# Decoder layer with a mixture of experts: one expert per loop turn, one branch per expert, and the splits of the weights in another order

### What is the reference?

```python
def _L0_ffn_ref(x, Wg, bg, W1, b1, W2, b2):
    B, S, D, H, E = (8, 1024, 512, 2048, 16)
    ...
    cap = -(-n_tok // n_exp)
    score = jax.nn.softmax(xf @ Wg + bg, axis=-1)
    gate = jnp.max(score, axis=-1)
    idx = jnp.argmax(score, axis=-1)
    ...
    buf = jnp.zeros((n_exp, cap, d), x.dtype).at[idx, safe_pos].add(jnp.where(keep[:, None], xf, 0.0))
    h = jax.nn.relu(jnp.einsum('ecd,edh->ech', buf, W1) + b1[:, None, :])
    y = jnp.einsum('ech,ehd->ecd', h, W2) + b2[:, None, :]
    out = y[idx, safe_pos] * gate[:, None]
    out = jnp.where(keep[:, None], out, 0.0)
    return out.reshape(x.shape)
```

### Which lines change?

The loop of every engine holds one expert per turn. TensorE runs F0(e) always with both tiles, loads the expert's count once, and branches once over all that is left: F1, S0, F2, S1, F3, S2, T(e+1), S3(e). The gathered rows (XE, X2E) and the second bias (B2) have one buffer, and the first bias of all experts is loaded once. F signals after every second of its four blocks, and relu, split and S follow in halves. ScalarE and VectorE split the W1 quarter two ahead and the W2 quarter one ahead, behind the hidden values of the current quarter. A 17th gather and transposition run at the end.

```diff
@@ buffers
-    XE, X2E = (sb(n, [P, 2, ST, D], F32) for n in ("XE", "X2E"))
+    XE, X2E = (sb(n, [P, ST, D], F32) for n in ("XE", "X2E"))
...
-    B1, B2 = sb("B1", [P, 2, HE // P], F32), sb("B2", [P, 2, D], F32)
+    B1, B2 = sb("B1", [P, NE * HB], F32), sb("B2", [P, D], F32)
...
-    def pairs(eng, body):
-
-        for r in range(2):
-            body(r, r, 0, r == 0, False)
-        with eng.Fori(1, NE // 2 - 1) as g:
-            for r in range(2):
-                body(2 * g + r, r, g, False, False)
-        for r in range(2):
-            body(NE - 2 + r, r, NE // 2 - 1, False, r == 1)
@@ SyncE
+            def body(e):
                 for q in range(NQ):
-                    if q + 1 < NQ:
-                        load1(e, q + 1)
-                    elif not last:
-                        load1(e + 1, 0)
-                    if q == 0:
-                        biases(e, r)
-                        if first:
-                            sp.wait_ge(x_landed[0], 16 * ST)
-                    load2(e, q)
+                    load1(e + 1 + (q + 2) // NQ, (q + 2) % NQ)
+                    if q == 1:
+                        bias(e)
+                    load2(e + 1 + (q + 1) // NQ, (q + 1) % NQ)
...
+            with sp.Fori(1, NE - 2) as e:
+                body(e)
@@ GpSimd
+            def body(e):
+                gather_x3(e + 1)
+                write(e - 1)
+                gather_x2(e)
...
+            with pool.Fori(2, NE) as e:
+                gather_x3(e)
+                write(e - 1)
+                gather_x2(e)
+            gather_x3(NE)
+            write(NE - 1)
@@ ScalarE
+            def hidden(e, q):
+                n = NQ * e + q
+                for half in range(HALVES):
+                    act.wait_ge(h_done, HALVES * n + half + 1)
+                    wait(act, hlo, HALVES * (n - 1) + half + 1)
+                    for k in (2 * half, 2 * half + 1):
+                        col = e * HB + q * QC + k
+                        act.activation(HR[:, k, :], pH[:, q % 2, k, :], ACT.Relu,
+                                       bias=B1[:, col:col + 1] if isinstance(e, int) else
+                                       B1[:, bass.ds(col, 1)]).then_inc(relu, 1)
+                    act.wait_ge(relu, QC * n + 2 * half + 2)
+                    if half == 0:
+                        wait(act, w2_done, n - 1)
+                    s = slice(2 * half, 2 * half + 2)
+                    act.activation(Hh[:, q % 2, s, :], HR[:, s, :], ACT.Copy).then_inc(hhi, 1)
+
+            def body(e, last):
                 for q in range(NQ):
...
+                    hidden(e, q)
+                    if q == NQ - 1 and not last:
                         x_hi(e + 1)
...
+                    if q + 2 < NQ or not last:
+                        w1_hi(e + (q + 2) // NQ, (q + 2) % NQ)
+                    if q + 1 < NQ or not last:
+                        w2_hi(e + (q + 1) // NQ, (q + 1) % NQ)
...
+            with act.Fori(1, NE - 1) as e:
+                body(e, False)
+            body(NE - 1, True)
@@ VectorE
+            def body(e, first, last):
                 for q in range(NQ):
...
+                    if q == 0 and not first:
+                        finish(e - 1)
+                    for half in range(HALVES):
+                        s = slice(2 * half, 2 * half + 2)
+                        dve.wait_ge(hhi, HALVES * (NQ * e + q) + half + 1)
+                        dve.tensor_tensor(Hl[:, q % 2, s, :], HR[:, s, :], Hh[:, q % 2, s, :].bitcast(F32),
+                                          ALU.subtract).then_inc(hlo, 1)
+                    if q == NQ - 1 and not last:
                         x_lo(e + 1)
...
+                    if q + 2 < NQ or not last:
+                        w1_lo(e + (q + 2) // NQ, (q + 2) % NQ)
+                    if q + 1 < NQ or not last:
+                        w2_lo(e + (q + 1) // NQ, (q + 1) % NQ)
...
+            with dve.Fori(1, NE - 1) as e:
+                body(e, False, False)
@@ TensorE
             def first_product(e, q, tiles):
...
-                mm.then_inc(h_done, 1)
+                    if m % 2 == 1:
+                        mm.then_inc(h_done, 1)

             def second_product(e, q, tiles):
-                pe.wait_ge(hlo, NQ * e + q + 1)
                 pe.wait_ge(w2lo, NQ * e + q + 1)
...
+                    for half in range(HALVES):
+                        if t == 0:
+                            pe.wait_ge(hlo, HALVES * (NQ * e + q) + half + 1)
...
-            def by_load(e, work):
-
-                if isinstance(e, int) and e == 0:
-                    return work(ST)
-                full = pe.value_load(...)
-                with pe.If(full < TOK):
-                    work(ST)
-                with pe.Else():
-                    work(1)
-
-            def body(e, r, u, first, last):
-                by_load(e, lambda tiles: first_product(e, 0, tiles))
-                if not first:
-                    by_load(e - 1, lambda tiles: second_product(e - 1, NQ - 1, tiles))
-                by_load(e, lambda tiles: middle(e, tiles))
-                if not last:
-                    transposes(e + 1, 1 - r, u + r)
-                by_load(e, lambda tiles: second_product(e, NQ - 2, tiles))
+            def rest(e, tiles):
+
+                first_product(e, 1, tiles)
+                second_product(e, 0, tiles)
+                first_product(e, 2, tiles)
+                second_product(e, 1, tiles)
+                first_product(e, 3, tiles)
+                second_product(e, 2, tiles)
+                transposes(e + 1)
+                second_product(e, 3, tiles)
...
-            transposes(0, 0, 0)
-            pairs(pe, body)
-            by_load(NE - 1, lambda tiles: second_product(NE - 1, NQ - 1, tiles))
+            transposes(0)
+            first_product(0, 0, ST)
+            rest(0, ST)
+            with pe.Fori(1, NE) as e:
+                first_product(e, 0, ST)
+                full = pe.value_load(whole[0:1, bass.ds(ST * e + 1, 1)], min_val=0, max_val=2 * TOK)
+                with pe.If(full < TOK):
+                    rest(e, ST)
+                with pe.Else():
+                    rest(e, 1)
```

More of the change, by code:

```diff
@@ L1164, in experts @@
     NT = NE * ST
+    HB = HE // P
+    HALVES = 2
     raw1, raw2 = (sb(n, [P, NQ, 4, 512], F32) for n in ("raw1", "raw2"))
     W1h, W1l, W2h, W2l = (sb(n, [P, 2, 4, 512], F32R) for n in ("W1h", "W1l", "W2h", "W2l"))
-    XE, X2E = (sb(n, [P, 2, ST, D], F32) for n in ("XE", "X2E"))
+    XE, X2E = (sb(n, [P, ST, D], F32) for n in ("XE", "X2E"))
     XTh, XTl = (sb(n, [P, DC, CAP], F32R) for n in ("XEh", "XEl"))
@@ L1170, in experts @@
     Hh, Hl = (sb(n, [P, 2, QC, CAP], F32R) for n in ("Hh", "Hl"))
-    B1, B2 = sb("B1", [P, 2, HE // P], F32), sb("B2", [P, 2, D], F32)
+    B1, B2 = sb("B1", [P, NE * HB], F32), sb("B2", [P, D], F32)
     Y = sb("Y", [P, ST, D], F32)
     MR = sb("MR", [NT, P, 2], F32)
-    token, near, gate = (sb(n, [P, NT], F32) for n in ("token_e", "near_e", "gate_e"))
+    token, gate = (sb(n, [P, NT], F32) for n in ("token_e", "gate_e"))
+    near = sb("near_e", [P, NT + ST], F32)
     whole = sb("whole_token", [P, NT], I32)
-    GI, OI = sb("GI", [P, 2, ST], U32), sb("OI", [P, ST], U32)
+    G3, G2, OI = (sb(n, [P, ST], U32) for n in ("G3", "G2", "OI"))
     pX = ps("pX", [P, DC, CAP])
@@ L1181, in experts @@
     w1_landed, w2_landed = ([sem(f"{n}{k}") for k in range(NQ)] for n in ("w1_landed", "w2_landed"))
-    b_landed, x_landed, x2_landed = ([sem(f"{n}{k}") for k in range(2)] for n in ("b_landed", "xe_landed", "x2e_landed"))
+    b1_landed, b2_landed, x_landed, x2_landed = (sem(n) for n in ("b1_landed", "b2_landed", "xe_landed", "x2e_landed"))
     map_landed, map_turned, map_step, map_done = (sem(n) for n in ("map_landed", "map_turned", "map_step", "map_done"))
-    gi_done, oi_done, scattered = sem("gi_done"), sem("oi_done"), sem("y_scattered")
+    g3_done, g2_done, oi_done, scattered = sem("g3_done"), sem("g2_done"), sem("oi_done"), sem("y_scattered")
     passed, sp_passed = sem("passed"), sem("sp_passed")
@@ L1221, in load1 @@
             def load1(e, q):
-                wait(sp, w1lo, NQ * (e - 1) + q + 1)
+                if isinstance(e, int):
+                    wait(sp, w1lo, NQ * (e - 1) + q + 1)
+                else:
+                    wait_apart(sp, w1lo, NQ * (e - 1) + q + 1, sp_passed)
                 sp.dma_start(raw1[:, q, :, :], quarter(w1_v, e, q)).then_inc(w1_landed[q], 16)
@@ L1230, in load2, with bias @@
                 sp.dma_start(raw2[:, q, :, :], quarter(w2_v, e, q)).then_inc(w2_landed[q], 16)
-            def biases(e, r):
+            def bias(e):
                 if isinstance(e, int):
-                    wait(sp, y_done, e - 1)
-                    b1, b2 = dram["b1"][e], dram["b2"][e:e + 1, :]
-                else:
[L1237 to L1240, removed]
@@ L1242, in body @@
-            def body(e, r, u, first, last):
-                for q in range(NQ):
```

(168 more changed lines are left out.)

### Where does the old version spend its time?

The page is one execution under the profiler, slowest core; times in us unless marked ns, Lnnn a source line. Parts: engine busy times, 40 slices in busy tenths (PEclk is TensorE's granted clock), DMA queues, the critical chain, the costliest instruction groups (busy, mean ns, idle before and its releaser), DMA issues. The chain is left out here.

```text
span 2098.5 us, 36788 instructions
## 1 busy us (share of the span) xinstructions
PE 1903.3 (91%) x12922; PEld 1743.1 (83%) x12923; DVE 1176.0 (56%) x2054; ACT 1021.8 (49%) x1595; POOL 466.8 (22%) x670
## 2 busy tenths in 40 slices
PE   5699999999999999985989995699998989899996
PEld 4499999999999999974989994598888888888895
DVE  4555555555555555544677773355555565465663
ACT  4355555555555555442444441456555555465662
POOL 1111111111111111111335454222122232122111
PEclk8799999999999999997999997799999999998898
DMA  7300000000000000004435442876656566484650
GB/s 265 119 11 31 30 30 30 30 30 30 31 30 30 30 30 30 20 21 154 139 118 150 144 124 85 310 248 212 231 177 217 201 231 219 176 285 160 225 181 14
DMA packets 123839, 253.44 MB, mean 121 GB/s; under 512 B 13059, under 2 KB 13219, under 8 KB 123200
## 3 DMA queue, kind: packets, MB, share of 16 engines
q1 hardware_dynamic: 113248, 224.26, 31.5%
q0 software_dynamic: 10464, 27.29, 3.6%
HBM read 207.47 MB, written 47.15 MB: 121 GB/s over the span
## 5 line engine op out<-in xcount | busy, mean ns | idle before, releaser
L68 PE MATMUL pH<-XEh,W1h 128*128 128x256 f32 (+1 forms) x1024 | 297.0, 290 | 30.6 <-issue 28.5
L68 PE MATMUL pM<-Uh,Wgh 128*128 128x256 f32 x1152 | 323.3, 281 | 0.0
L69 PE MATMUL pM<-Ul,Wgh 128*128 128x256 f32 x1152 | 322.9, 280 | 0.0
L70 PE MATMUL pM<-Uh,Wgl 128*128 128x256 f32 x1152 | 322.0, 280 | 0.0
L70 PE MATMUL pH<-XEh,W1l 128*128 128x256 f32 (+1 forms) x1024 | 297.9, 291 | 0.0
L69 PE MATMUL pH<-XEl,W1h 128*128 128x256 f32 (+1 forms) x1024 | 297.7, 291 | 0.0
L68 PEld LDWEIGHTS pH<-XEh,W1h 128*128 128x128 f32 x1024 | 207.4, 203 | 31.4 <-issue 29.3
L526 DVE SCALAR_TENSOR_TENSOR TI<-TI,U 128x256 f32<-128x256 f32 x96 | 63.1, 657 | 291.6 <-ACT BE L468 291.6
L68 PE MATMUL pM<-XTh,Wih 128*128 128x256 f32 x768 | 223.4, 291 | 2.0 <-DVE XTl L494 2.0
L69 PE MATMUL pM<-XTl,Wih 128*128 128x256 f32 x768 | 217.2, 283 | 0.0
L70 PE MATMUL pM<-XTh,Wil 128*128 128x256 f32 x768 | 217.1, 283 | 0.0
(11 more groups left out here) (211 smaller groups left out, 4379.9 us busy)
## 6 DMA issues: line engine op xcount, KB each, us to landing
raw<-in_W SPq DMA_DIRECT2D x128, 1024.0 KB, 7.2
x<-X SPq DMA_DIRECT2D x64, 256.0 KB, 2.4
X<-in_x SPq DMA_DIRECT2D x16, 512.0 KB, 4.1
R<-in_x SPq DMA_DIRECT2D x16, 512.0 KB, 3.6
x<-R SPq DMA_DIRECT2D x16, 512.0 KB, 2.8
XA<-x SPq DMA_DIRECT2D x32, 256.0 KB, 3.7
R<-x SPq DMA_DIRECT2D x32, 256.0 KB, 3.2
out_dram<-X SPq DMA_DIRECT2D x32, 256.0 KB, 2.4
```

The costliest lines, as they stand in the source:

```text
L68: mm(out, ah, bh, start=start and k == 0, stop=False)
L69: mm(out, ah, bl, start=False, stop=False)
L70: last = mm(out, al, bh, start=False, stop=stop and k == n - 1)
```

### How long did it take before?

| what | value |
|---|---|
| median time | 2103.26 us |
| the profiled execution's own span | 2098.5 us |
| PE busy, whole span | 1903.3 us (91%) |
| DVE busy / ACT busy | 1176.0 us (56%) / 1021.8 us (49%) |
| mean granted TensorE clock | 0.945 of full speed |
| first matmul of the stage (map transposed) | 1319.88 us |
| instruction fetches by DMA (q8) | 103 packets, 1.69 MB |

### What was expected?

The prediction took TensorE's issue to set the pace where the change acts. Turns +31, splits and halves -3, short branches -15 and clock +4 gave +17 us, so 2120 us, range 2065 to 2152.

### What happened to the run time?

Run time went down by 4.0%.

The kernel after takes 2016.36 us (median of four runs, 2015.84 to 2017.34) against 2102.41 us before in the same comparison: a ratio of 0.9597, interval 0.9583 to 0.961, some 86 us less. Its profiled execution spans 2014.3 us.

The account below looks back on a forecast made before the run.

Parts of the forecast that it names:

- PE is bound by its issue and waits for hardly any data: Expert stage: TensorE's issue sets the pace, 46.2 us in 15 waits; largest data wait after the first transposes 2.1 us.
- about 3 us on the new splits and halves: Expert stage: the earlier splits and the hand-over in halves remove about 3 us of PE's waits for data.
- Before, the loop turns back 5 times; after, 14 times. That is 9 more at 2.6 to 4.3 us: TensorE's loop end: each extra turn back costs a long gap before pH; +23 to +39 us, say +31.
- The far jump stays, once per expert: no saving there: Gaps ahead of or inside the transposes: code fetch behind a jump over the large Else block, 3.6 us, unchanged.
- The sum of +17 us: Whole kernel: turns, splits, short branches and clock together make it 17 us slower, so 2120 us.
- -15 for short branches: TensorE's expert loop: some forty short branches go, most without a gap of their own; 15 us saved.
- +4 for the clock: TensorE's granted clock: each long gap also drops it, which adds 4 us.
- a way to the other side: Four branches per expert and their value loads cause the gaps; three quarters of 46 us go; faster by over 0.3%: 0.34.

### Why was the prediction wrong?

The main cause: TensorE's loop body became small enough, 496 matmuls in place of 1072, to stay on the chip between turns. Before, each turn fetched about 11 packets of 16 KB of code, and jumps and the loop's turn waited for them: 52.1 us of idle gaps, data waits included, and some 40 us more in matmuls at the lower clock behind them. After, those are 1.4 and 4 us, and no code is fetched in the last 588 us. It is shown from both sides. The old kernel with only its loop body cut to 688 matmuls, by running the first product always at full width, took 2025.6 us, with four branches per expert as before. The new kernel with two experts per loop turn in place of one, 992 matmuls, took 2123.95 us, with nothing else changed. The kernel before took 2098.82 us beside both.

- That PE is bound by its issue and waits for hardly any data: right. The prediction put about 3 us on the new splits and halves, and that fits: the old ones, with the smaller body, come within 9 to 11 us of the new kernel; about 7 us of these are wider matmuls in light experts, and 3.1 us are waits for split weights.
- "Before, the loop turns back 5 times; after, 14 times. That is 9 more at 2.6 to 4.3 us": this is the step that failed. The gaps did stand at the loop's turn, but the turn by itself was not what cost. PE waited for a fetch of code that was no longer on the chip: in the 6.6 us gap at a turn two packets of code land. With the smaller body 14 turns cost no visible gap, where six turns of the loop with two experts stood still 35.5 us together. The +31 us that it put on the turns multiplied a cost that the change removed.
- "The far jump stays, once per expert: no saving there": failed for the same reason. The issue gaps ahead of and inside the transposes, 17.7 us before, are gone; a far jump inside code that stays costs no gap here.
- The size of code was in sight before. The table of the kernel before had 103 instruction packets of 1.69 MB in all; the times at which they came show about 11 per turn, and the new body is less than half as large.
- The sum of +17 us is not borne out where the code does not stay either. There the new kernel takes +25 us with two experts per turn (2123.95 - 2098.82) and +16 us with three, but those loops turn back 6 and 4 times against 5 before, so that the prediction's terms (3.4 us for each turn, -3 for the splits, -15 for short branches, +4 for the clock) would have given a gain of some 11 and 17 us. That the figures lie near +17 is luck.
- The prediction named a way to the other side with a wrong mechanism and too small a size: branches and count loads, near 2065 us. The branches cost nothing visible once the body stays. The size was short because only three quarters of the issue gaps were to go, where all did, and because the slow clock behind them was put at a few us (the sum has a term of +4 us for it), where the starts of the matmuls give a saving of some 36 us: a gap of 3.6 us was followed by matmuls 0.43 us apart in place of 0.23 us.

On the fetches the Trainium skill, "Runtime: NRT & Kernel Launch", section "Instruction fetch mechanics", has the rule: "A taken branch whose target isn't in the current 2-page window forces a DMA fetch of the target page before execution can continue". The kernels whose loop is fetched agree with it: their stalls stand at the loop's turn and at jumps, with 16 KB packets landing in them. The kernels whose loop stays do not: a body of 496 matmuls and as many weight loads, four or five packets long by an estimate from the kernel before (11 packets for 1072 matmuls), turns back 14 times, and no packet comes in the last 588 us. The measurement decides: a jump within a loop that fits needs no fetch. The same section gives TensorE room for 2048 instructions. Counting a matmul and a weight load as one each, a body of 2 x 688 = 1376 stayed here and one of 2 x 976 = 1952 did not, and some control instructions come on top of both; so the runs leave open whether the limit is the page's figure or lies below it.

### What carries over to other kernels?

Before pricing branches or loop turns, look at the instruction queue in a window inside the loop: if packets arrive on every turn, the body does not stay. Shrinking it until it stays removed all issue gaps here, with one branch per expert and with four. Unrolling two or three bodies into one turn cost 108 and 99 us, more than the whole change had brought. And price an issue gap together with the matmuls at the lower clock behind it; here these added some 70% of the gaps' own time.

### What did the runs show of the hardware?

- A loop of TensorE of 688 matmuls (the old kernel with its first product always at full width) ran without an issue gap, and some 410 us of it without an instruction fetch. Loops of 976 and 992 matmuls (the old kernel without the branch on its first quarter, the new one with two experts per turn) fetched 23 and 21 packets between 1600 and 1800 us and stood still 36.6 and 56.5 us at issue. No size between 688 and 976 was run.
- Straight-line code is fetched without a visible cost: the smaller old kernel took 5 packets between 1800 and 2000 us, behind its loop, with no issue gap. With two experts per turn all 18 gaps stand at the loop's turn, six matmuls behind it, or at a jump into a light expert's arm.
- A still larger body was not slower: with three experts per turn (1488 matmuls) the kernel took 2115.11 us, with two (992) 2123.95 us. It turns back 4 times in place of 6 and has 14 gaps of 50.1 us in place of 18 of 56.5 us, with nearly the same number of packets (98 and 101).
